# Row sums of one more turn by VectorE instead of TensorE, in a two-layer graph kernel

## What was changed

`PE_SUMS` goes from 4 to 3. In the fourth turn (units 24 to 31) TensorE no longer multiplies the units with ones, ScalarE no longer copies those sums, and VectorE runs `row_sum` on the four pairs, ahead of the cutoff in the units behind the first two; the load into a buffer of `raw` then waits for that row sum too. `squared_by_dve` also hangs on `PE_SUMS`, so four squares of the turn pass from VectorE to ScalarE. The list of banks loses an entry that is no longer used.

```diff
-PE_SUMS = 4
+PE_SUMS = 3
 def squared_by_dve(u):
     return u < PE_SUMS * G and u % (4 if u < G else 2) == (3 if u < G else 1)
...
-        sum_bank = [mix[0], mix[3], mix[4], mix[5]]
+        sum_bank = [mix[0], mix[3], mix[4]]
```

## The computation

```
# x (4096,128), adj (4096,4096), all f32
h = max(layernorm(x), 0)
w = where(adj < 1, exp(-(1/adj - 1)**2 / 0.5), 0)
x = x + w @ (h @ W0 + B)                      # layer 0
h = max(layernorm(x), 0)
A = adj + eye(4096)
d = sum(A, axis=1) ** -0.5                    # the row sums
x = x + relu((d[:,None] * A * d[None,:]) @ (h @ W1.T))   # layer 1
```

## Where the time went without the edit

| what | value |
|---|---|
| time, median of 3 runs (lowest to highest) | 596.5 us (594.94 to 597.69) |
| the profiled execution: time, span | 593.92 us, 592.1 us |
| TensorE busy | 528.7 us (89%) |
| VectorE busy | 472.2 us (80%) |
| ScalarE busy | 462.4 us (78%) |
| busy in 200 to 260 us: TensorE, VectorE, ScalarE | 59.88, 53.82, 56.63 us |
| busy in 260 to 320 us: TensorE, VectorE, ScalarE | 55.01, 59.55, 56.42 us |
| granted TensorE clock, mean | 0.965 |

### One profiled run, no edit

One profiled execution on the slowest core, in us unless ns is written; L12 is line 12 of the kernel. 1 busy time (PEld: TensorE's weight loads), 2 busy tenths in 40 slices (PEclk: granted clock), 3 DMA queues, 4 the chain that ended last, 5 costly groups with the idle time before them and its releaser, 6 DMA issues.

```text
span 592.1 us, 4974 instructions
## 1 busy us (share of the span) xinstructions
PE 528.7 (89%) x1579; PEld 239.3 (40%) x1579; DVE 472.2 (80%) x552; ACT 462.4 (78%) x305; POOL 41.4 (7%) x68
## 2 busy tenths in 40 slices
PE   2458796979989999999979998989999999999994
PEld 1244433323433444344434444434444444445452
DVE  5899988999899898999999599995999379003156
ACT  2299899999999999998999949999699948900010
POOL 0343300000000000000000000000000000201000
PEclk9759897999999999999979999999999999999998
DMA  6999999999999999979989959994888220399122
GB/s 170 223 234 318 331 330 336 344 326 295 367 323 339 346 344 260 303 232 355 231 192 315 254 163 251 343 261 104 213 213 214 71 71 6 137 424 361 66 71 71
DMA packets 93340, 145.19 MB, mean 245 GB/s; under 512 B 10369, under 2 KB 84354, under 8 KB 84354
## 3 DMA queue, kind: packets, MB, share of 16 engines
q1 hardware_dynamic: 88274, 108.17, 66.8%
q0 software_dynamic: 5040, 36.70, 16.6%
HBM read 106.04 MB, written 38.80 MB: 245 GB/s over the span
## 4 chain that ended last, share of the span: by engine, by line
PE 45%; ACT 23%; DVE 15%; SPq 8%; issue 5%; DMA 3%; DVEq 0%
PE acc L394 17%; PE mix L417 12%; PE mix L407 10%; SPq L296 7%; ACT wt L546 6%; ACT wt L551 6%; DVE kept L665 6%; ACT wt L556 5%; ACT wt L565 5%; DVE wt L680 3%; DVE rowpart L673 2%; DMA adj_t_spill<-kept 2%; PE acc L417 2%; PE mix L425 1%; DVE wt L686 1%
## 5 line engine op out<-in xcount | busy, mean ns | idle before, releaser
L394 PE MATMUL acc<-wt,msg 128*128 128x512 f32 x512 | 238.1, 609 | 15.8 <-ACT wt L565 8.9
L394 PEld LDWEIGHTS acc<-wt,msg 128*128 128x128 f32 x512 | 95.7, 193 | 146.1 <-issue 121.3
L665 DVE STREAM_TRANSPOSE kept<-raw 128x2048 f32<-128x2048 f32 x64 | 147.4, 2304 | 6.9 <-DMA adj_t_spill<-kept 5.1
L680 DVE SCALAR_TENSOR_TENSOR wt<-kept 128x2048 f32<-128x2048 f32 x64 | 146.5, 2288 | 1.7
L546 ACT ACTIVATE wt<-wt 128x2048 f32<-128x2048 f32 x64 | 121.7, 1902 | 19.9 <-DVE wt L680 19.9
L551 ACT ACTIVATE wt<-wt 128x2048 f32<-128x2048 f32 x64 | 121.6, 1900 | 0.5
L407 PE MATMUL mix<-kept,support 128*128 128x512 f32 x224 | 101.2, 595 | 1.7 <-DVE kept L665 1.7
L565 ACT ACTIVATE wt<-wt 128x2048 f32<-128x2048 f32 x50 | 95.0, 1899 | 0.0
L556 ACT ACTIVATE wt<-wt 128x2048 f32<-128x2048 f32 x50 | 94.9, 1897 | 0.0
L417 PE MATMUL mix<-late,support 128*128 128x512 f32 x208 | 93.5, 593 | 1.3 <-DVE support L791 1.3
L673 DVE TENSOR_REDUCE rowpart<-raw 128x16 f32<-128x4096 f32 x16 | 70.1, 4380 | 0.0
(11 more groups left out here) (87 smaller groups left out, 254.2 us busy)
## 6 DMA issues: line engine op xcount, KB each, us to landing
raw<-in_adj_dram SPq DMA_DIRECT2D x512, 128.0 KB, 6.3
adj_t_spill<-kept SPq DMA_DIRECT2D x35, 1024.0 KB, 9.8
late<-adj_t_spill POOLq DMA_DIRECT2D x26, 1024.0 KB, 8.4
raw<-adj_t_spill POOLq DMA_DIRECT2D x9, 1024.0 KB, 9.1
x<-in_x_dram SPq DMA_DIRECT2D x32, 64.0 KB, 2.7
out_dram<-kept SPq DMA_DIRECT2D x32, 64.0 KB, 1.8
w_sb<-in_L_gnn_W_dram SPq DMA_DIRECT2D x1, 64.0 KB
late<-in_L_gnn_W_dram SPq DMA_DIRECT2D x1, 64.0 KB
```

The lines of the kernel that those rows point to most:

```text
L394: mm = nc.tensor.matmul(acc0[:], msg[:, col(u) * T + k, :], wt[:, u % WTS, k, :], start=(first and k == 0), stop=(last and k == T - 1))
L665: nc.vector.transpose(dst, src).then_inc(turned, 1)
L680: nc.vector.scalar_tensor_tensor(out=wt[:, u % WTS], in0=v, scalar=CUTOFF, in1=v, op0=ALU.is_lt, op1=ALU.mult).then_inc(cut_done, 1)
```

## Forecast, written ahead of the run

The prediction took nearly full ScalarE to bound the fourth turn: 6.6 us more work less at most 3.2 us hidden, at least 3.4 us, about 4.5 us with cutoff waits; 596.5 + 4.5 = 601.0 us, range 596.5 to 605.0 us.

## Timing with the edit

The kernel now needs 0.56% more time.

The changed kernel takes 599.35 us, median of 20 runs (595.86 to 601.43), beside 595.95 us (593.82 to 597.83) for the kernel before in 20 runs of the same session: 1.0056 times the time, 95% interval 1.0041 to 1.0072, or 3.4 us slower. The profiled execution has a span of 597.6 us, 5.5 us more than the one before.

A forecast was written before the change was run, and what follows sets the result against it.

The forecast's parts named there:

- ScalarE's added work: Fourth turn: ScalarE gets four squares, 7.2 us more, less one 0.6 us copy of sums, so 6.6 us.
- The durations and the moved work: Fourth turn: TensorE loses 8.8 us; VectorE gets 8.3 us more from 4.38 us row sums and 2.29 us squares; ScalarE 6.6 us.
- ScalarE can hide at most its 3.2 us of waiting: Stretch holding the fourth turn: waits of 1.3 us for TensorE and 1.9 us for VectorE limit what ScalarE can hide.
- the floor of the forecast: ScalarE leaves the fourth turn at least 3.4 us later.
- The cutoff behind the row sum, about 1.1 us more: Fourth turn, every second unit: row sum ahead of cutoff makes ScalarE wait, so delay about 4.5 us, not 3.4 us.
- Nothing behind gives this back: From 302.69 to 329.80 us ScalarE runs back to back, then TensorE's work is unchanged, so the 4.5 us delay stays.
- TensorE's freed time becomes idle time: The 8.8 us freed on TensorE gain nothing, since its later products wait for weights that come no sooner.
- the forecast's strongest way to the other side: TensorE bounds the fourth turn's first half; losing 4.4 us of sums ends it 4 us earlier, 592.5 us; faster-by-over-0.5% chance 0.08.

## Looking back

### Why the prediction held, and which of its steps failed

The forecast was 601.0 us (596.5 to 605.0), slower by over 0.5% as the likeliest. Measured: 599.35 us against 595.95 us, ratio 1.0056 (1.0041 to 1.0072), so slower, with 3.4 us instead of 4.5 us; that it is over 0.5% isn't certain, as the interval reaches below it. The number came out; the mechanism written down for it, ScalarE's added work, did not.

**The main cause is VectorE's row sums.** Four reductions of 4.38 us for four squares of 2.29 us give VectorE 8.3 us more in the fourth of the eight turns. It had 7.0 us of waits between 192 and 335 us, which hold the fourth and fifth turns, kept 1.0 us of them and so hid 6.0 us; it then was busy 119.17 of the 120 us from 200 to 320 us, and up to 247.74 us ScalarE waited for it, 3.6 us in all. With the row sums of that turn cut down to 0.14 to 0.18 us each and all else as changed the kernel took 595.0 us, 0.9976 (0.9956 to 0.9997) of before, so the whole cost was gone. With the four squares left out and the row sums kept it took 598.48 us, still 1.0046 (1.0024 to 1.0068) of before.

Two limits of this. The sums were left out there, not given back to TensorE: with the four squares on ScalarE and the sums on TensorE the kernel took 597.53 us, 1.0030 (1.0009 to 1.0051) of before, so the change as a whole splits into 1.8 us that come with the squares and 1.6 us that come with moving the sums, if it is made in that order. And VectorE's own sum, 8.3 - 6.0 = 2.3 us, is short of the measured 3.4 us. In the profiled executions the two turns are 2.6 us longer, which is near it; where the rest lies isn't shown. From 247.74 us to the copy that ends the fifth turn ScalarE works without a wait too, so in the changed kernel the two engines are both close to full.

**The durations and the moved work: right.** A square on ScalarE took 1.9 us and a row sum 4.38 us, in both kernels. The ones-matmuls' busy time fell by 7.1 us, not 8.8 us.

**"ScalarE can hide at most its 3.2 us of waiting" failed.** The forecast put the cost on ScalarE: 6.6 us more, less the waits in the stretch that holds the turn, so 3.4 us at least. It counted the waits of that stretch alone. ScalarE waited for VectorE another 3.6 us in the fifth turn, and here ScalarE, running behind through the fourth turn, hid work in the waits of the fifth. When neither VectorE nor TensorE had the row sums, ScalarE's 6.6 us cost nothing: its waits between 192 and 335 us went from 6.8 us to none. That the measured 3.4 us equals the floor of the forecast is luck: VectorE's row sums kept 3.6 us of these 6.8 us of waits alive, which leaves 3.2 us hidden, as many as the forecast had for another reason.

**The cutoff behind the row sum, about 1.1 us more: failed.** The forecast added this because VectorE's cutoff, for which ScalarE waits, now stands behind a row sum in every second unit. ScalarE did come to wait in the fourth turn as it had waited in the fifth, 3.6 us, but the order wasn't what it cost: with the cutoff put ahead of the row sum again the kernel took 599.56 us, and ScalarE waited 3.7 us instead of 3.6 us. VectorE has no time left in these turns, so its order only moves waits. This term is the difference between 4.5 and 3.4 us.

**"Nothing behind gives this back": right from the fifth turn's end on, wrong within it.** The copy that lets TensorE begin the next turn started 7.8 us later behind the fourth turn, but only 3.8 us later behind the fifth, in which ScalarE no longer waited. Of both delays 1.2 us were there before the fourth turn began.

**TensorE's freed time becomes idle time: held only in part.** Without the ones-matmuls and ScalarE's copy of their sums, squares left with VectorE, the kernel took 594.61 us, ratio 0.9986 (0.9968 to 1.0004). So the forecast's strongest way to the other side, 592.5 us because four units' sums leave TensorE's chain, had at most a small part. It isn't nothing in every setting: with the squares on ScalarE, the sums by TensorE made it 597.53 us and no sums at all 595.0 us. In the former ScalarE waited 2.2 us for TensorE and made the copy of 0.6 us, in the latter neither, which is about these 2.5 us; no run takes the two apart.

**The clock and the loads** aren't the cause in these turns. TensorE's granted clock from 200 to 260 us was 0.91 instead of 1.00, but ScalarE waited for TensorE nowhere between 192 and 335 us in the changed kernel, and neither did VectorE; nor did VectorE wait there for a load.

The Trainium skill, "VectorE: DVE Perf Modes", in "The perf-mode tier table", has `tensor_reduce` at the basic rate alone for f32, and its "Rules for kernel authors" advise to consider restructuring one on the hot path. The trace agrees in that the row sum is no faster for an element than another f32 operation: 4,096 elements a lane took 4.38 us, 2,048 of the cutoff 2.29 us, so 1.07 and 1.12 ns an element.

### What to carry to other kernels

Before moving work onto an engine, add up its idle time over all the stretches through which it can run behind, and the same for each engine that feeds it: here ScalarE's 6.6 us were free once no engine had the row sums of the turn, and VectorE's 8.3 us were not, though VectorE was the less busy of the two from 200 to 260 us before the change (53.82 us, ScalarE 56.63 us). A wait of engine A for engine B is room for more work on A only as long as B isn't given more as well. When two engines are near full, leave out the work of one at a time; the sum alone gave the right size for the wrong engine. Then also put the work back where it was instead of leaving it out: the two gave 597.53 and 595.0 us here.

### What the runs showed of the hardware that was not expected

Sums by ones-matmuls, in which TensorE adds up over the partitions by multiplying with a matrix of ones, are cheap here: the eight instructions of one unit, 32 columns of weights each, four groups of columns side by side, took 1.07 us in TensorE's timeline of before, and eight with all 128 columns 3.60 us:

```profile
210.90 3.60 PE L417 MATMUL mix<-late,support 128*128 128x512 f32 x8
214.43 1.07 PE L425 MATMUL mix<-kept,ones 128*32 128x512 f32 x8
```

(start us, us, engine, line, operation.) A row sum of VectorE takes 4.38 us for two units, 2.19 us each. The Trainium skill, "TensorEngine Tiling (Array Packing)", in "Theoretical Speedup", has up to four times where a dimension is at most 32; this trace shows 3.60 / 1.07 = 3.4 times.
